# Two queue orders for one layer kernel: SyncE asks for a pair's gates two states back instead of one

**Profile.** The page is one execution under the profiler, slowest core; times in us unless marked ns, Lnnn a source line. Parts: engine busy times, 40 slices in busy tenths (PEclk is TensorE's granted clock), DMA queues, the critical chain, the costliest instruction groups (busy, mean ns, idle before and its releaser), DMA issues.

```text
span 567.7 us, 7918 instructions
## 1 busy us (share of the span) xinstructions
PE 508.1 (90%) x1666; PEld 279.1 (49%) x1666; DVE 485.4 (86%) x1150; ACT 468.6 (83%) x922; POOL 472.4 (83%) x438
## 2 busy tenths in 40 slices
PE   2148999999999989999999999989999999999996
PEld 1025545464555545555455545545455554555552
DVE  3647899889988899889998889889998899979993
ACT  2767799798987989888986999869998789978872
POOL 2399889897998979897998978989898979979762
PEclk9998999999999999999999999999999999999998
DMA  8946877897869877697678877697777976789951
GB/s 202 326 163 227 272 250 228 282 321 248 268 201 359 267 260 255 235 383 253 241 251 314 302 261 259 195 365 269 268 248 236 360 254 238 236 331 351 321 183 38
DMA packets 65649, 149.32 MB, mean 263 GB/s; under 512 B 14048, under 2 KB 31040, under 8 KB 65600
## 3 DMA queue, kind: packets, MB, share of 16 engines
q1 hardware_dynamic: 63728, 147.07, 77.0%
q10 hardware_dynamic: 1872, 1.75, 0.9%
HBM read 143.03 MB, written 5.77 MB: 262 GB/s over the span
## 4 chain that ended last, share of the span: by engine, by line
POOL 44%; issue 26%; PE 14%; DVE 13%; DMA 2%; POOLq 1%; ACT 0%; SPq 0%; DVEq 0%; ACTq 0%
POOL yacc L549 15%; POOL bc_rows L540 9%; PE DN L1087 7%; POOL xn L446 3%; DVE g L834 3%; DVE relu L884 3%; DVE bc_rows L896 2%; PE U L1037 2%; PE U L1038 2%; PE U L1039 2%; DVE DC L943 2%; POOL xt L453 2%; POOL rstd L440 1%; DMA bc_rows<-bc_dram 1%; POOL ot L521 1%
## 5 line engine op out<-in xcount | busy, mean ns | idle before, releaser
L1087 PE MATMUL DN<-act,down 128*128 128x512 f32 x512 | 262.3, 594 | 1.8 <-ACT act L718 1.8
L884 DVE SCALAR_TENSOR_TENSOR relu<-U,gate_rows 128x512 f32<-128x512 f32 x256 | 173.7, 678 | 36.2 <-PE U L1039 18.3
L718 ACT ACTIVATE act<-relu 128x512 f32<-128x512 f32 x272 | 169.1, 622 | 37.4 <-DVE relu L884 31.9
L549 POOL TENSOR_TENSOR yacc<-yacc,bc_rows 128x512 f32<-128x512 f32 x120 | 153.8, 1282 | 43.5 <-DVE bc_rows L896 43.5
L1037 PE MATMUL U<-x_hi,up_hi 128*128 128x512 f32 x256 | 164.0, 641 | 15.3 <-DVE relu L884 13.6
L540 POOL TENSOR_TENSOR bc_rows<-dtx_all,bc_rows 128x512 f32<-128x512 f32 x128 | 164.6, 1286 | 13.5 <-DMA bc_rows<-bc_dram 13.5
L943 DVE TENSOR_TENSOR_SCAN DC<-DC,carry,bc_rows 128x512 f32<-128x512 f32 x96 | 122.7, 1278 | 0.0
L1087 PEld LDWEIGHTS DN<-act,down 128*128 128x128 f32 x512 | 95.6, 189 | 28.8 <-ACT act L718 6.5
L1038 PE MATMUL U<-x_lo,up_hi 128*128 128x512 f32 x256 | 101.4, 396 | 0.0
L1039 PE MATMUL U<-x_hi,up_lo 128*128 128x512 f32 x256 | 101.0, 394 | 0.0
L1037 PEld LDWEIGHTS U<-x_hi,up_hi 128*128 128x128 f32 x256 | 48.3, 188 | 103.5 <-DVE relu L884 61.0
(11 more groups left out here) (113 smaller groups left out, 495.1 us busy)
## 6 DMA issues: line engine op xcount, KB each, us to landing
bc_rows<-bc_dram SPq DMA_DIRECT2D x128, 512.0 KB, 5.9
gate_rows<-gate_dram SPq DMA_DIRECT2D x128, 512.0 KB, 4.8
xs<-in_L_attn_x SPq DMA_DIRECT2D x8, 256.0 KB, 5.2
down<-in_L_ffn_down_w SPq DMA_DIRECT2D x8, 256.0 KB, 4.9
xr<-in_L_attn_x SPq DMA_DIRECT2D x8, 256.0 KB, 6.4
rest_kept_dram<-rest SPq DMA_DIRECT2D x8, 256.0 KB, 4.4
out<-res SPq DMA_DIRECT2D x8, 256.0 KB, 4.5
dtx_all<-in_L_ffn_up_w SPq DMA_DIRECT2D x3, 512.0 KB, 5.4
```

The costliest lines, as they stand in the source:

```text
L549: g.tensor_tensor(yacc[:, :], yacc[:, :], c_rows[:, (c * N + n) % BUFS, :], ALU.add).then_inc(yacc_done, 1)
L718: a.activation(act_at(c, slot), relu[:, slot % 2, :], ACT.Square).then_inc(sq_done, 1)
L884: v.scalar_tensor_tensor(out=relu[:, slot % 2, :], in0=U[slot % 2][:, :], scalar=0.0, in1=gate_rows[:, k // 2 % SBUFS, slot % 2, :], op0=A ...
L1087: mm(DN[:, :], w, act_at(c, slot), start=slot == 0, stop=slot == SLOTS - 1).then_inc(down_done, 1)
```

**Starting point.**

| | us |
|---|---|
| median of 3 runs | 568.28 (566.95 to 568.99) |
| profiled execution, its own time | 569.49 |
| its span in the trace | 567.7 |
| busy in the span: PE | 508.1 |
| DVE | 485.4 |
| POOL | 472.4 |
| ACT | 468.6 |

**Reference program.**

```python
dt = soft_clamp(softplus(xn @ Wdt.T + bdt), 0.001, 0.1, 0.5)
B, C = xn @ WB.T, xn @ WC.T                       # 16 states
h[t] = exp(clamp(dt[t] * A)) * h[t-1] + dt[t] * B[t] * xn[t]      # (128 features, 16 states)
y[t] = sum over the 16 states of h[t] * C[t] + Dp * xn[t]
routed = sum over 64 experts e of combine[:, e] * (relu(xn @ up[e])**2 @ down[e])
shared = relu(xn @ shared_up)**2 @ shared_down
out = x + y + routed + shared
```

**Change tried.** In the order for chunks 1 to 7, the gate request that follows row request n is number n − 2 instead of n − 1. The two requests that are then left over, N − 2 and N − 1, both come after the last row request. Chunk 0 keeps its order. No request is added or removed, none changes its waits, its buffer or its size, and nothing changes on the other four engines.

```diff
                     if n == 15:
                         store_result(c - 1)
                     rows(c, n)
-                    if n:
-                        gates_in(c, n - 1)
+                    if n > 1:
+                        gates_in(c, n - 2)
+                gates_in(c, N - 2)
                 gates_in(c, N - 1)
```

**After the run.** Change in run time: -1.3%.

| | before | changed |
|---|---|---|
| median | 568.63 us (566.95 to 569.59, 4 runs) | 561.14 us (560.98 to 561.48, 4 runs) |
| profiled execution, own time / span | 569.49 / 567.7 | 561.20 / 559.4 |

The ratio is 0.9872, 95% interval 0.9856 to 0.9887: faster by 1.3%, some 7.3 us. The spans differ by 8.3 us. The changed file has one line more, so its lines from the change on are numbered one higher: L541 answers to L540, L822 to L821.

A forecast was written before the change was run, and what follows sets the result against it. No engine is full; hand-overs between engines set the time, and POOL's 9.9 us of row waits were reachable. 5.7 + 0.8 = 6.5 us off 569.49 gives 563.0, for the runs 561.8, stated as 562.0; range 559 to 568.5.

The forecast's parts named there:

- The place and the chain: At chunk starts, row request 2 goes 5.3 us sooner, ending POOL's slot 1 wait that delays xn, PE, ACT and DVE.
- ACT's wait before x_hi: Sign of being right: ACT's wait for the transposes before x_hi falls under about 1.1 us, from 2.26 in chunk 3.
- POOL's waits for DVE's products: Sign of being right: these POOL waits, 27.9 us over chunks 1 to 6, grow by what POOL gained.
- The main term, 5.7 us: All of DVE's x_lo waits over the six chunks that prepare another come back, 5.7 us.
- The second-order term, 0.8 us by way of ACT's sig: DVE's later waits for ACT's sig, 3.7 us in six chunks, shrink by 0 to 1.5 us; middle taken, 0.8.
- The last chunk at nothing: POOL's 1.14 us slot 1 wait in the last chunk goes but gains nothing; bounds 0 and 1.14.
- Gate requests and gate write at nothing: Later gate requests and a gate write travelling beside rows 2 cost 0; for the write, between 0 and 5 us.
- the slower rival: At the starts of 7 chunks, the gate write waits behind rows 2 and delays DVE: 572.3 us, chance 0.10.
- The rule of the Trainium skill: HBM access takes 0.2 us on average, 2 at high load: gate write up to 1.8 later, some 3 us cost.
- The rival in which all of POOL's waits come back: POOL itself sets the pace at chunk ends, so 9.9 us and the last chunk's 1.14 return: 557.2 us, chance 0.12.
- The rival in which DVE waits again in the same chunk: DVE waits instead at the next hand-over, for U or ACT, or rows land no earlier: 567 to 569, chance 0.16.

The follow-up runs named there:

- experiment 1: Against the kernel before, only row request 2 moved ahead of gate request 0 and its wait for the gate write; 561.45 us, ratio 0.9887.
- experiment 2: Against the kernel before, row requests 3 to 15 moved ahead of one gate request, row request 2 did not; 569.48 us, ratio 1.0022.
- experiment 3: Kernel before with SyncE's order kept, but POOL's inject of state 2 moved behind xn in slot 2, except in the last chunk; 560.75 us, ratio 0.9876.
- experiment 4: The changed kernel with chunk 7 put back to the order of before; 560.98 us, ratio 0.9876 to the kernel before.
- three states back: Against the kernel before, gate request n - 3 instead of n - 1 follows row request n; 561.55 us, ratio 0.9893.
- four back: Against the kernel before, gate request n - 4 instead of n - 1 follows row request n; 580.18 us, ratio 1.0197.

**Why the prediction was right, and where not.**

**The place and the chain: right.** Row request 2 went out right after the `yacc` of state 12, in chunk 3 3.6 us ahead of gate request 0 where I had put some 5 (3.3 to 5.7 over chunks 1 to 7), and POOL's slot 1 no longer waits. Experiments 1 and 2 give the whole gain to this one request, and experiment 3 shows that it cost time only through xn behind it.

Two of the signs that I had named came out otherwise. ACT's wait before x_hi was to be under about 1.1 us and is 1.35 in chunk 3: it fell by 0.91, and not by POOL's whole 1.16. And POOL's waits for DVE's products were to grow by what POOL gained, which was 9.1 us in chunks 1 to 6 (9.9 to 0.8), but they grew by 1.5 (27.9 to 29.4): DVE itself came 7.9 us earlier, as is worked out below, so that little was left to wait for. The sign left DVE's own gain out.

**The main term, 5.7 us: right.** All of DVE's x_lo waits in chunks 1 to 6 are gone.

**The second-order term, 0.8 us by way of ACT's sig: wrong mechanism, too small.** The sig waits stayed, 3.6 against 3.7. So 0.8 of the forecast 6.5 us stood for a wait that did not move, and that it brought the sum nearer to the result is luck. What DVE gained beside x_lo lies between x_lo and sig: in chunk 3 from 9.11 us (246.88 to 255.99) to 8.71, in chunk 1 from 9.33 to 8.91. The rows of the changed kernel's DVE, chunk 1 and then sig of chunk 3 (its x_lo is the 243.92 above):

```profile
114.05 0.66 DVE L822 TENSOR_TENSOR x_lo<-M,x_hi 128x512 fp32r<-128x512 f32 x1
...
122.96 0.96 DVE L827 RECIPROCAL sig<-sig 128x64 f32<-128x64 f32 x2 [0.59 <-ACT sig L624]
...
252.63 0.96 DVE L827 RECIPROCAL sig<-sig 128x64 f32<-128x64 f32 x2 [0.37 <-ACT sig L624]
```

And one place in this stretch where a wait went, in chunk 3, with PE's last matmul of the `U` that it reads, first before and then changed:

```profile
251.78 0.40 PE L1039 MATMUL U<-x_hi,up_lo 128*128 128x512 f32 x1
...
252.27 0.69 DVE L884 SCALAR_TENSOR_TENSOR relu<-U,gate_rows 128x512 f32<-128x512 f32 x1 [0.32 <-issue]
```

```profile
248.39 0.40 PE L1040 MATMUL U<-x_hi,up_lo 128*128 128x512 f32 x1
...
248.88 0.69 DVE L885 SCALAR_TENSOR_TENSOR relu<-U,gate_rows 128x512 f32<-128x512 f32 x1
```

The profile names no releaser for the 0.32, but in both traces the `mul` starts 0.09 us after this matmul's end (252.18 and 248.79): it goes with PE, not with ACT. And PE came further ahead than DVE. In chunk 3 its transposes start 3.34 us earlier (245.47 to 242.13), the `mul` 3.39 us earlier, but x_lo only 2.96 us, since DVE had no more than its wait to give up there and was then busy itself. Before, the transposes ended 0.75 us ahead of x_lo in five of the six chunks, and with the change 1.14 to 1.20 us. In the sixth, chunk 2, they ended 1.03 and 1.04 us ahead, and there the stretch gained least. I had used PE's figure, 7.2 against DVE's 5.7, only as a bound: what PE gains beyond DVE's wait at x_lo was the term that I left out. Over the six chunks the stretch is shorter by 0.42, 0.19, 0.40, 0.34, 0.41 and 0.42, 2.2 us. With 5.7 that is 7.9 of the span's 8.3; the rest, 0.4, I cannot place. The link through PE is read from the traces and not tested by a run.

**The last chunk at nothing: right**, by experiment 4. But I had overlooked half of what there was to lose: behind the 1.14 us of slot 1, POOL in the kernel before also waits 2.37 us for the rows of state 3 (its inject at 506.74), so the upper bound was 3.5 us and not 1.14.

**Gate requests and gate write at nothing: right.** The write landed in 5.1, 6.1 and 7.4 us (least, median, longest of chunks 1 on) against 5.4, 6.4 and 7.4 in the earlier trace rows, though rows 2 now travel beside it. In experiment 1, where they do so too, the median is 6.4 and the longest 7.8. So the slower rival, which needed some 3.3 us more, has no ground here. The rule of the Trainium skill that I weighed there ("DMA: Bandwidth & Descriptors", "Latency and other measured facts"), a slower access at high load, made no difference to the write in this trace. What did grow is the landing of the gate requests, from a median of 4.8 us to 5.5, and it was covered: DVE first used gates 0 at 1.5 to 4.0 us after their landing in chunks 1 to 7 (1.9 to 3.3 before). The cover of the later gate requests holds for three states back and is used up at four.

**The sum:** 6.5 us forecast, 7.3 by the ratio and 8.3 by the spans of the two profiled executions, of which the one before was 0.9 us above its kernel's median. The rival in which all of POOL's waits come back (11 us) did not occur: the waits of the last chunk were worth nothing, and part of what POOL gained in the others it waits for DVE instead (27.9 to 29.4 us). The rival in which DVE waits again in the same chunk did not occur.

**What to carry to other kernels.**

In an in-order request queue, look for the request with the longest wait (here the one for a DRAM write) and ask what stands behind it that could already go; here moving that one past it gave the whole gain, and a longer lead of the thirteen others none. Price a late transfer by what stands behind its reader on the reader's engine, not by the reader's wait: waits for rows were worth some 7 us in all ahead of xn and nothing in the last chunk. And before a request is put off, look for the loop that runs through its new predecessor: as long as it closes faster than the work goes round the cost is nothing, and past that point it is paid at every turn. Compare at the tightest turn and with the slowest landing, not with the averages: four back passed on average and was 2% slower than the kernel before.

**What the runs showed beyond that.**

Where POOL's slot 1 waits for the late DMA, the executions scatter: 566.3 to 570.4 us in 13 runs of the kernel before, and 567.2 to 572.3 in 10 runs of experiment 2. Without the wait they lie within 561.0 to 561.5 (the change) and 560.5 to 560.9 (experiment 3). The steadier time was not forecast. It fits a path that no longer includes a transfer's landing, but there are only 4 runs of each of these two, and no run tests the cause.
